# Linear attention and experts in one kernel: bias columns first, two steps moved, and the middle norm's root on ScalarE

## The chip, the cores and the metric

The kernel runs on all 8 cores of one Trainium2 chip. Each core has TensorE (PE, its weight loads shown as PEld), VectorE (DVE), ScalarE (ACT), GpSimd (POOL) and SyncE (SP), which run their own instruction queues and wait for each other by semaphores. The time is that of the slowest core, in microseconds (us) on the device.

## The reference

The input is `x`, 8 batches of 256 tokens with 128 channels; core i computes batch i. All cores share the weights.

```
mod = silu(c) @ wmod          # six rows of 128: sa, ca, ga, sb, cb, gb
ga, gb = sign * max(|.|, 0.25)
h = layernorm(x) * (1 + ca) + sa
x = x + ga * attention(h)     # 12 layers, 16 heads, no softmax: (q k^T) v, projection, residual
h = layernorm(x) * (1 + cb) + sb        # the middle norm
x = x + gb * moe(h)           # 8 experts, top 2 of the softmaxed gate, a * sigmoid(b), shared Wo
```

`bqkv` and `bproj` are the biases of the layers. Their `q` part and `bproj` are laid out as columns of one input, `b_cols` (128 x 24 values).

## The kernel before, in words

Attention without softmax is linear, so the kernel never carries the 256 tokens through the layers. It carries two 128x128 matrices: `t`, which says how the first normed input `w` maps to the current state, and `u`, which is `t` times the Gram matrix of `w`. Each of the 12 layers (`for layer in range(L)`, once in the text of each engine) makes `k`, `gv`, `q`, `gq` from them, `m = k^T gv` under a mask of the heads, `s` and `gs` from `m`, and adds the projection to `t` and `u`. After layer 11 a matrix `a` goes over the tokens, the middle norm follows, then a router and the experts: 14 units (7 experts by 2 halves of the tokens) in slots of PSUM, and the last expert in turned form.

The order of the work is written out by hand, one queue for each engine. The places that matter here:

- **Start.** SP issues the loads of `x` and of the weights. ACT issues `c_mod` (L584), `bkv_rows` (L586) and `bcol_sb`, the bias columns (L587). PE runs 8 matmuls on ones, waits for `silu_ready`, makes the modulation (`mod_bank`), spreads two rows of biases (`bank<-bkv_rows,ones`, 128x512), then sums the tokens (`ones_g_bank`, `bank<-w,ones`) and makes the Gram matrix. DVE computes `beta`, running sums of the projection biases (L742), then `u0_shift` (L746) and `u0_t` (L750) from the token sum. PE's first use of `u0_t` is `bank<-w_sb,u_t`. ACT copies `bq_mean` and `beta_mean` from the columns, then `ones_g` and `g_col`.
- **Gate row.** In layer 9 (`LAST - 2`), after the lost-bias matmul `bank<-bcol_sb,w_sb`, PE computes the row `ga` into `u_bank`, for which it waits until `u` has been copied out (`u_ready`). ACT copies it twice (L665, L666). In layer 10 the same is done for `gb` into the spare bank, copied by L647 and L648. In layer 11 the turning matmuls of the tokens (L318) write over the spare bank and wait for `gb_copied`.
- **Middle norm.** ACT squares and sums (L674) into `var2`. GpSimd raises to -1/2 (L225, shown as `rstd<-var,neg_half`). DVE copies `xc1` out of PSUM (L903), then scales the identity by the result (`rstd_diag`, L906), which PE multiplies with `xc1`.
- **Router and units.** DVE makes `h_t`, `h_lo`, then `x1` (L922), then `largest` and `below` of the logits. ACT makes the sigmoids of the scores (L693, L694) and of each unit (L688). DVE multiplies a unit's halves with the kept score (`gm`, L939), which frees its slot. The first step of a unit is its bias: a matmul `bank<-b_parts,sel_r` on PE, or, for the units in `BY_ACT`, a copy by ACT (L700) ahead of the sigmoid two units earlier.

All matmuls go through the helper at L315 and all turns through L318, so these lines are shared.

## Time and profile before

| | |
|---|---|
| median of 3 runs | 75.3 us (75.0, 75.3, 76.81) |
| profiled execution | 74.95 us |
| its span, slowest core (core 1) | 73.2 us |
| spans of the eight cores, 0 to 7 | 71.9, 73.2, 72.2, 72.1, 71.4, 71.9, 71.9, 71.5 us |
| PE busy, core 1 | 66.5 us, 91% of the span, 458 instructions |
| DVE, ACT, POOL busy | 43.6, 35.1, 40.9 us |

The span runs from the first to the last instruction of a core; the profiled execution's own time also holds what lies around it. Times in the rows count from the start of a core's span. "Idle before" names what an engine waited for; a row with `xN` merges N instructions. PE's share is of pipelined matmuls, and says that it is rarely without work, not how fast it is. An f32 matmul shows as two passes.

### The profile page before, as it was taken

What the parts mean: (1) busy time and instruction counts of PE and PEld (TensorE: products, weight loads), DVE (VectorE), ACT (ScalarE), POOL (GpSimd) and SP (SyncE); (2) the same over time, 40 slices, a digit from 0 to 9 for tenths busy, and PEclk for the clock granted to TensorE, in tenths of its full rate; (3) what the DMA queues carried; (4) which work ended last, traced back from release to release, by engine and by line L of the source; (5) the groups of instructions that cost most, each with busy time, mean ns of one, the idle gap of its engine ahead of it and who ended that gap; (6) DMA issues with size and microseconds to landing.
All of it is one profiled execution on the core that took longest, in us unless ns stands there. A gap on an engine that the chain in (4) does not pass through costs nothing.

```text
span 73.2 us, 1476 instructions; the slowest of 8 cores (71.4 to 73.2 us)
## 1 busy us (share of the span) xinstructions
PE 66.5 (91%) x458; PEld 60.4 (82%) x458; DVE 43.6 (60%) x167; ACT 35.1 (48%) x114; POOL 40.9 (56%) x72
## 2 busy tenths in 40 slices
PE   4999349999999999999999998989999999999960
PEld 4977249999999999999999998979857887889950
DVE  0063066154638255776868575864259999996660
ACT  0655040535442428396776864514422569667500
POOL 6227028006696663899999999000299009998000
PEclk9999995599999999999999999999999999999999
DMA  0987999999998999987500000000000000000002
GB/s 0 251 123 210 325 404 310 266 177 154 296 322 296 348 310 309 295 226 268 170 16 0 0 0 0 0 0 0 9 0 4 0 0 0 0 0 0 0 9 72
DMA packets 5114, 9.46 MB, mean 129 GB/s; under 512 B 1377, under 2 KB 2273, under 8 KB 4850
## 3 DMA queue, kind: packets, MB, share of 16 engines
q1 hardware_dynamic: 4672, 9.15, 43.5%
q10 hardware_dynamic: 434, 0.21, 1.0%
q8 instruction: 4, 0.07, 0.3%
q14 instruction: 4, 0.03, 0.1%
HBM read 9.23 MB, written 0.13 MB: 128 GB/s over the span
## 4 chain that ended last, share of the span: by engine, by line
PE 80%; DMA 10%; DVE 2%; issue 1%; POOL 1%; ACTq 1%; ACT 1%; DVEq 0%; POOLq 0%
PE bank L315 78%; DMA bcol_sb<-b_cols 10%; PE bank L318 1%; POOL bkv_rows L213 1%; ACT h_hi L683 1%; ACTq L586 1%; DVE u_t L750 0%; DVEq L45 0%; DVE u_shift L746 0%; DVE tu L777 0%; DVE gv L762 0%; DVE base L1010 0%; POOL ones L211 0%; DVE out_sb L1015 0%; DVE beta L742 0%
## 5 line engine op out<-in xcount | busy, mean ns | idle before, releaser
L252 POOL TENSOR_SCALAR gq_bias<-ones_g,bq_left 128x128 f32<-128x128 f32 x9 | 5.4, 600 | 8.7 <-ACT bq_left_mean L626 8.7
L755 DVE SCALAR_TENSOR_TENSOR k<-bkv_sb,bank 128x128 f32<-128x128 f32 x12 | 3.5, 288 | 10.9 <-PE bank L315 10.9
L248 POOL TENSOR_SCALAR gv_bias<-bkv_sb,g_col 128x128 f32<-128x128 f32 x11 | 6.6, 601 | 3.6 <-ACT g_col L614 3.6
L639 ACT ACTIVATE s<-bank 128x128 f32<-128x128 f32 x12 | 3.3, 277 | 10.9 <-PE bank L315 10.9
L255 POOL TENSOR_SCALAR u_bias<-ones_g,beta 128x128 f32<-128x128 f32 x10 | 7.6, 759 | 0.0
L315 PE MATMUL bank<-w_sb 128*128 128x256 f32 x22 | 7.2, 413 | 0.0
L315 PE MATMUL bank<-w_sb,tu 128*128 128x128 f32 x44 | 7.1, 282 | 0.0
L315 PEld LDWEIGHTS bank<-w_sb,tu 128*128 128x128 f32 x44 | 6.3, 199 | 0.3
L939 DVE SCALAR_TENSOR_TENSOR gm<-bank,kept,sig 128x256 f32<-128x256 f32 x14 | 6.2, 478 | 0.6 <-ACT sig L688 0.6
L315 PE MATMUL bank<-tu,w_sb 128*128 128x128 f32 x42 | 6.5, 275 | 0.0
L618 ACT ACTIVATE w_ahead<-bank 128x256 f32<-128x256 f32 x11 | 4.2, 383 | 4.4 <-PE bank L315 4.4
L688 ACT ACTIVATE sig<-bank 128x256 f32<-128x256 f32 x14 | 5.1, 380 | 2.1 <-PE bank L315 2.0
L315 PE MATMUL bank<-gv,k 128*128 128x128 f32 x24 | 5.6, 318 | 0.3 <-DVE gv L762 0.3
L315 PE MATMUL bank<-w_hi,h_hi 128*128 128x512 f32 x14 | 5.6, 402 | 0.2 <-ACT h_hi L683 0.2
L858 DVE TENSOR_TENSOR m<-bank,head_mask 128x128 f32<-128x128 f32 x12 | 3.5, 292 | 3.9 <-PE bank L315 3.9
L315 PE MATMUL bank<-w_hi,h_lo 128*128 128x512 f32 x14 | 5.6, 402 | 0.0
L309 POOL TENSOR_TENSOR acc<-acc,gm 128x256 f32<-128x256 f32 x8 | 5.6, 733 | 0.0
L315 PEld LDWEIGHTS bank<-tu,w_sb 128*128 128x128 f32 x42 | 5.6, 192 | 0.0
L315 PE MATMUL bank<-w_lo,h_hi 128*128 128x512 f32 x14 | 5.5, 394 | 0.0
L315 PEld LDWEIGHTS bank<-ones 128*128 128x128 f32 x20 | 4.1, 292 | 1.6 <-POOL ones L211 1.0
L315 PE MATMUL bank<-ones 128*128 128x128 f32 x20 | 4.3, 382 | 1.1 <-POOL ones L211 1.1
L282 POOL TENSOR_TENSOR w_lo<-w_sb,w_hi 128x512 fp32r<-128x512 f32 x4 | 5.1, 1268 | 0.0
(195 smaller groups left out, 185.8 us busy)
## 6 DMA issues: line engine op xcount, KB each, us to landing
w_sb<-w_layer SPq DMA_DIRECT2D x12, 320.0 KB, 9.5
w_sb<-w_t SPq DMA_DIRECT2D x2, 1024.0 KB, 17.5
bkv_sb<-b_kv SPq DMA_DIRECT2D x2, 512.0 KB, 10.9
b_wide<-b_sel SPq DMA_DIRECT2D x1, 1024.0 KB, 14.5
bkv_sb<-b_kv SPq DMA_DIRECT2D x1, 256.0 KB, 8.0
wmod_sb<-wmod_rest SPq DMA_DIRECT2D x1, 256.0 KB, 19.4
c_mod_sb<-c_mod ACTq DMA_DIRECT2D x1, 128.5 KB, 3.0
x_sb<-x SPq DMA_DIRECT2D x1, 128.0 KB, 3.2
```

Source lines behind the costliest of these rows:

```text
L248: nc.gpsimd.tensor_scalar(gv_bias[:, layer, :], bkv_sb[:, layer, SECOND], g_col[:], None, ALU.mult).then_inc(S["gv_bias_ready"], 1)
L252: nc.gpsimd.tensor_scalar(gq_bias[:, layer, :], ones_g[:], bq_left[:, layer:layer + 1], None, ALU.mult).then_inc(S["gq_bias_ready"], 1)
L255: nc.gpsimd.tensor_scalar(u_bias[:, layer, :], ones_g[:], beta[:, layer:layer + 1], None, ALU.mult).then_inc(S["u_bias_ready"], 1)
L282: nc.gpsimd.tensor_tensor(w1_lo[:, e, :], w1_sb[:, e, :], f32(w1_hi[:, e, :]), ALU.subtract).then_inc(S["low_by_pool"], 1)
L309: nc.gpsimd.tensor_tensor(acc[:, t], before, gm[:, e, t], ALU.add).then_inc(S["acc_step"], 1)
L315: return nc.tensor.matmul(dst, lhs_t, rhs, start=start, stop=stop, skip_group_check=True)
L618: nc.scalar.activation(w_ahead[:, layer % AHEAD, :], spare_bank[:, BOTH], ACT.Copy).then_inc(S["ahead_ready"], 1)
L639: nc.scalar.activation(s[:], s_bank[:, FIRST], ACT.Copy).then_inc(S["s_ready"], 1)
L688: nc.scalar.activation(sig[:, n % SLOTS, :], unit_slots[:, n % SLOTS, H:H1], ACT.Sigmoid).then_inc(S["sig_ready"], 1)
L755: nc.vector.scalar_tensor_tensor(out=k[:], in0=bkv_sb[:, layer, FIRST], scalar=1.0 / P, in1=k_bank[:, FIRST], op0=ALU.mult, op1=ALU.add).t ...
L858: nc.vector.tensor_tensor(m[:], m_bank[:, FIRST], head_mask[:], ALU.mult).then_inc(S["m_ready"], 1)
L939: nc.vector.scalar_tensor_tensor(out=gm[:, e, t, :], in0=unit_slots[:, n % SLOTS, 0:H], scalar=kept[:, t, e:e + 1], in1=sig[:, n % SLOTS, ...
```

## The change

Four edits, of which the last two touch several engines:

1. ACT issues the bias columns ahead of `c_mod` and `bkv_rows`. DVE computes `beta` behind `u0_t` and not ahead of `u0_shift`. ACT copies `ones_g` and `g_col` ahead of `bq_mean` and `beta_mean`.
2. PE computes the `ga` row into `m_bank`, in layer 9 right behind `gs`, without the wait for `u`; ACT copies it ahead of the bias columns of that layer; PE's `m` of layer 10 waits for these copies.
3. The middle norm's root: ACT takes `Sqrt` of the variance, DVE the reciprocal. A `Sqrt` on a dummy column in layer 10 loads the function's table early, a `Sigmoid` on a dummy column behind `h_hi` loads the other one again.
4. The two `x1` steps go from DVE to GpSimd, and unit 6's bias from PE to ACT (`BY_ACT`).

```diff
-    BY_ACT = (7, 9, 11, 13)
+    BY_ACT = (6, 7, 9, 11, 13)
...
-        ga_bank, a_bank, mod2_bank, wt_bank = u_bank, k_bank, gq_bank[:, 2 * P:2 * P + 2], spare_bank
+        ga_bank, a_bank, mod2_bank, wt_bank = m_bank, k_bank, gq_bank[:, 2 * P:2 * P + 2], spare_bank
...
-            pool.wait_ge(S["squared"], NT)
-            reciprocal_root(var2[:], rstd2[:], "rstd2_done")
...
+            pool.wait_ge(S["xc1_ready"], NT)
+            for t in range(NT):
+                nc.gpsimd.tensor_scalar(x1[:, t, :], xc1[:, t, FIRST], xc1[:, t, MEAN_COL:WIDE], None,
+                                        ALU.add).then_inc(S["x1_ready"], 1)
...
+                if layer == LAST - 1:
+                    pe.wait_ge(S["ga_copied"], 2)
                 mm(m_bank[:, FIRST], k[:], gv[:]).then_inc(S["m_done"], 1)
...
                     mm(gs_bank[:, FIRST], m[:], gq[:]).then_inc(S["gs_done"], 1)
+                if layer == LAST - 2:
+                    pe.wait_ge(S["wmod_in"], 16)
+                    mm(ga_bank[:, FIRST], silu_bc[:], wmod_sb[:, 0, :]).then_inc(S["ga_row_mm"], 1)
...
-                    if layer == LAST - 2:
-
-                        pe.wait_ge(S["u_ready"], LAST)
-                        pe.wait_ge(S["wmod_in"], 16)
-                        mm(ga_bank[:, FIRST], silu_bc[:], wmod_sb[:, 0, :]).then_inc(S["ga_row_mm"], 1)
...
+            act.dma_start(bcol_sb[:], b_cols).then_inc(S["bcol_in"], 16)
             act.dma_start(c_mod_sb[:], c_mod).then_inc(S["c_mod_in"], 16)
             act.wait_ge(S["rows_cleared"], 1)
             act.dma_start(bkv_rows[0:1, :], b_kv[0:2].rearrange("(o l) c -> o (l c)", o=1)).then_inc(S["bkv_rows_in"], 16)
-            act.dma_start(bcol_sb[:], b_cols).then_inc(S["bcol_in"], 16)
...
                 elif layer == LAST - 1:
+                    nc.scalar.activation(loaded[:, 0:1], ones[:, 0:1], ACT.Sqrt).then_inc(S["root_loaded"], 1)
                     act.wait_ge(S["gb_row_mm"], 1)
...
+            act.wait_ge(S["squared"], NT)
+            nc.scalar.activation(std2[:], var2[:], ACT.Sqrt).then_inc(S["std2_done"], 1)
...
+            nc.scalar.activation(loaded[:, 1:2], ones[:, 0:1], ACT.Sigmoid).then_inc(S["sigmoid_loaded"], 1)
...
-            dve.wait_ge(S["bcol_in"], 16)
-            nc.vector.tensor_tensor_scan(beta[:], ones[:, 0:L], bcol_sb[:, 1, :], 0.0, ALU.mult,
-                                         ALU.add).then_inc(S["beta_ready"], 1)
             dve.wait_ge(S["shift_ready"], 1)
             dve.wait_ge(S["ones_g_mm"], 1)
...
                                            op0=ALU.mult, op1=ALU.add).then_inc(S["u0_ready"], 1)
+
+            dve.wait_ge(S["bcol_in"], 16)
+            nc.vector.tensor_tensor_scan(beta[:], ones[:, 0:L], bcol_sb[:, 1, :], 0.0, ALU.mult,
+                                         ALU.add).then_inc(S["beta_ready"], 1)
...
                 nc.vector.tensor_copy(xc1[:, t, :], attn_dve[t][:, 0:WIDE]).then_inc(S["xc1_ready"], 1)
+            dve.wait_ge(S["std2_done"], 1)
+            nc.vector.reciprocal(rstd2[:], std2[:]).then_inc(S["rstd2_done"], 1)
...
-            dve.wait_ge(S["xc1_ready"], NT)
-            for t in range(NT):
-                nc.vector.tensor_scalar(x1[:, t, :], xc1[:, t, FIRST], xc1[:, t, MEAN_COL:WIDE], None,
-                                        ALU.add).then_inc(S["x1_ready"], 1)
```

The gate row on PE, layer 9 from `gq,m` (the matmul that makes `gs`) to the next layer's first matmul, `gv,k`. `bank<-w_sb` is the weights ahead, `bank<-bcol_sb,w_sb` the lost bias. Before:

```order
L315 MATMUL bank<-gq,m 128x128
L315 MATMUL bank<-w_sb 128x256
L315 MATMUL bank<-w_ahead,s 128x128
L315 MATMUL bank<-w_ahead,gs 128x128
L315 MATMUL bank<-s,w_sb 128x128
L315 MATMUL bank<-gs,w_sb 128x128
L315 MATMUL bank<-bcol_sb,w_sb 128x1
L315 MATMUL bank<-wmod_sb,silu_bc 128x128
L315 MATMUL bank<-gv,k 128x128
```

Now:

```order
L319 MATMUL bank<-w_sb,tu 128x128 x2
L319 MATMUL bank<-q,m 128x128
L319 MATMUL bank<-gq,m 128x128
L319 MATMUL bank<-wmod_sb,silu_bc 128x128
L319 MATMUL bank<-w_sb 128x256
L319 MATMUL bank<-w_ahead,s 128x128
L319 MATMUL bank<-w_ahead,gs 128x128
L319 MATMUL bank<-s,w_sb 128x128
L319 MATMUL bank<-gs,w_sb 128x128
L319 MATMUL bank<-bcol_sb,w_sb 128x1
L319 MATMUL bank<-gv,k 128x128
```

The row `wmod_sb,silu_bc` has gone from behind the lost bias to ahead of the weights ahead, six matmuls earlier.

The first table load on ACT, in layer 10, with the copies of the `gb` row (`raw_gates`, `gate_size`) that the turning matmuls wait for. Before:

```order
L639 ACTIVATE s<-bank 128x128 [waits s_done]
L642 ACTIVATE gs<-bank 128x128 [waits gs_done]
L647 ACTIVATE raw_gates<-bank 128x128 [waits gb_row_mm]
L648 ACTIVATE gate_size<-bank 128x128
L639 ACTIVATE s<-bank 128x128 [waits s_done]
L651 ACTIVATE w_t<-bank 128x256 [waits wt_mm]
```

Now:

```order
L643 ACTIVATE s<-bank 128x128 [waits s_done]
L646 ACTIVATE gs<-bank 128x128 [waits gs_done]
L650 ACT_TABLE_LOAD
L650 ACTIVATE loaded<-ones 128x1
L652 ACTIVATE raw_gates<-bank 128x128 [waits gb_row_mm]
L653 ACTIVATE gate_size<-bank 128x128
L643 ACTIVATE s<-bank 128x128 [waits s_done]
```

A table load and a dummy activation stand between `gs` and the two copies.

The middle norm on DVE. Before:

```order
L900 TENSOR_SCALAR one_cb<-mod 128x1 [waits mod2_copied]
L903 COPY xc<-bank 128x130 [waits attn_done] x2
L906 TENSOR_SCALAR rstd_diag<-ident,rstd 128x128 [waits rstd2_done]
L906 TENSOR_SCALAR rstd_diag<-ident,rstd 128x128
L910 TENSOR_SCALAR h_t<-bank,one_cb,mod 128x128 [waits z_turned,one_cb_ready]
```

Now:

```order
L910 TENSOR_SCALAR one_cb<-mod 128x1 [waits mod2_copied]
L913 COPY xc<-bank 128x130 [waits attn_done] x2
L915 RECIPROCAL rstd<-std 128x2 [waits std2_done]
L918 TENSOR_SCALAR rstd_diag<-ident,rstd 128x128 [waits rstd2_done]
L918 TENSOR_SCALAR rstd_diag<-ident,rstd 128x128
L922 TENSOR_SCALAR h_t<-bank,one_cb,mod 128x128 [waits z_turned,one_cb_ready]
```

The reciprocal stands behind both copies of `xc` and ahead of the scaled identity.

## Rows read from the trace of the kernel before

**Rows 1.** All cores: us from the first to the last instruction, mean granted clock.

```profile
core 1: 73.2 us, clock 0.977
core 3: 72.1 us, clock 0.999
```

**Rows 2.** Chain of waits, core 1: start us, us, what.

```profile
2.01 7.33 DMA bcol_sb<-b_cols
```

**Rows 3.** Timeline, core 1, start: start us, us, what [idle before].

```profile
0.81 0.43 ACTq L584 DMA_DIRECT2D c_mod_sb<-c_mod  x1
2.39 1.28 ACT L590 ACT_TABLE_LOAD   x1 [2.39 <-POOL bkv_rows L213]
5.14 1.10 PE L315 MATMUL bank<-bkv_rows,ones 128*128 128x512 f32 x2
6.87 0.39 PE L315 MATMUL bank<-w,ones 128*128 128x128 f32 x2
10.24 0.49 PE L315 MATMUL bank<-w_sb,u_t 128*128 128x128 f32 x2 [2.32 <-DVE u_t L750]
```

**Rows 4.** Stretch, core 1: us, busy PE PEld DVE ACT POOL, clock, DMA.

```profile
10.24:15.00 4.76, 4.76 (x24) 4.47 (x25) 1.79 (x7) 1.24 (x5) 1.95 (x5) 0.64 1.04 291
```

**Rows 5.** Timeline, core 3, start.

```profile
5.76 2.05 PE L315 MATMUL bank<-bkv_rows,ones 128*128 128x512 f32 x2
9.64 0.35 DVE L746 TENSOR_SCALAR u_shift<-bank,shift 128x128 f32<-128x128 f32 x1 [0.74 <-PE bank L315]
10.53 0.44 PE L315 MATMUL bank<-w_sb,u_t 128*128 128x128 f32 x2
```

**Rows 6.** Timeline, core 1, PE at the ends of layers 8 and 9.

```profile
41.11 0.39 PE L315 MATMUL bank<-gs,w_sb 128*128 128x128 f32 x2
41.33 0.28 PE L315 MATMUL bank<-bcol_sb,w_sb 128*128 128x1 f32 x2
41.52 0.46 PE L315 MATMUL bank<-gv,k 128*128 128x128 f32 x2
44.48 0.28 PE L315 MATMUL bank<-bcol_sb,w_sb 128*128 128x1 f32 x2
45.36 0.39 PE L315 MATMUL bank<-gv,k 128*128 128x128 f32 x2
```

**Rows 7.** Timeline, core 1, layers 10 and 11.

```profile
47.12 0.28 ACT L642 ACTIVATE gs<-bank 128x128 f32<-128x128 f32 x1
47.52 0.27 ACT L648 ACTIVATE gate_size<-bank 128x128 f32<-128x128 f32 x1
48.93 0.38 PE L318 MATMUL bank<-ident,w 128*128 128x128 f32 x2
```

**Rows 8.** Timeline, core 1, the middle norm.

```profile
52.61 0.72 POOL L225 TENSOR_TENSOR rstd<-var,neg_half 128x2 f32<-128x2 f32 x1 [6.93 <-ACT squares L674]
53.02 0.29 DVE L903 COPY xc<-bank 128x130 f32<-128x130 f32 x1 [0.15 <-PE bank L315]
53.37 0.52 DVE L906 TENSOR_SCALAR rstd_diag<-ident,rstd 128x128 f32<-128x128 f32 x2
```

**Rows 9.** Instructions of L985, core 1: duration ns min/median/max, start, form.

```profile
L985 DVE RECIPROCAL inv<-denom x1: 150/150/150, 63.0 to 63.0; 128x2 f32<-128x2 f32 x1
```

**Rows 10.** Timeline, core 1, router and expert units.

```profile
56.26 0.67 DVE L922 TENSOR_SCALAR x<-xc 128x128 f32<-128x128 f32 x2
57.52 0.22 ACT L693 ACTIVATE sig_up<-below 128x16 f32<-128x16 f32 x1 [1.90 <-DVE below L952]
59.17 1.66 DVE L939 SCALAR_TENSOR_TENSOR gm<-bank,kept,sig 128x256 f32<-128x256 f32 x4
59.95 0.40 PE L315 MATMUL bank<-b_parts,sel_r 128*128 128x512 f32 x1
60.14 0.60 ACT L700 ACTIVATE bank<-b_wide 128x512 f32<-128x512 f32 x1 [0.31 <-DVE gm L939]
60.87 0.42 PE L315 MATMUL bank<-w_hi,h_hi 128*128 128x512 f32 x1
```

More of the change, by code:

```diff
@@ L131, in adaln_attention_moe @@
         squares, var2, rstd2 = sb("squares", [P, NT, P + 1]), sb("var2", [P, NT]), sb("rstd2", [P, NT])
+        std2, loaded = sb("std2", [P, NT]), sb("loaded", [P, 2])
         xc1, x1, x1_bo = sb("xc1", [P, NT, WIDE]), sb("x1", [P, NT, P]), sb("x1_bo", [P, NT, P])
@@ L157, in adaln_attention_moe @@
             wp_gain_ready wp_sum_ready gain_ready
-            mod2_mm mod2_copied one_cb_ready wt_mm wt_ready a_done a_ready attn_done squared xc1_ready rstd2_done
+            mod2_mm mod2_copied one_cb_ready wt_mm wt_ready a_done a_ready attn_done squared root_loaded sigmoid_loaded std2_done xc1_ready rstd2_done
             diag_scaled z_turned h_hi_ready h_ready h_lo_ready x1_ready logit_mm route below_ready sig_scores
@@ L606, in _ @@
                                  ACT.Copy).then_inc(S["bkv_first_ready"], 1)
+            act.wait_ge(S["u0_shift_ready"], 1)
+            nc.scalar.activation(ones_g[:], ones_g_bank[:, FIRST], ACT.Copy).then_inc(S["ones_g_ready"], 1)
+            act.wait_ge(S["u0_ready"], 1)
+            nc.scalar.activation(g_col[:], gram_bank[:, P:P + 1], ACT.Copy).then_inc(S["g_col_ready"], 1)
             act.wait_ge(S["bcol_in"], 16)
@@ L610, in _ @@
             nc.scalar.activation(beta_mean[:], beta[:], ACT.Copy, scale=1.0 / P).then_inc(S["beta_mean_ready"], 1)
-            act.wait_ge(S["u0_shift_ready"], 1)
-            nc.scalar.activation(ones_g[:], ones_g_bank[:, FIRST], ACT.Copy).then_inc(S["ones_g_ready"], 1)
-            act.wait_ge(S["u0_ready"], 1)
-            nc.scalar.activation(g_col[:], gram_bank[:, P:P + 1], ACT.Copy).then_inc(S["g_col_ready"], 1)
             def copy_ahead(layer):
@@ L653, in _ @@
                     copy_lost(1)
+                if layer == LAST - 2:
+                    act.wait_ge(S["ga_row_mm"], 1)
+                    nc.scalar.activation(raw_gates[:, FIRST], ga_bank[:, FIRST], ACT.Copy).then_inc(S["ga_copied"], 1)
+                    nc.scalar.activation(gate_size[:, FIRST], ga_bank[:, FIRST], ACT.Abs).then_inc(S["ga_copied"], 1)
                 if layer == 4:
@@ L662, in _ @@
                     round_weights(2 * (layer - 5) + 1)
-                if layer == LAST - 2:
-                    act.wait_ge(S["ga_row_mm"], 1)
-                    nc.scalar.activation(raw_gates[:, FIRST], ga_bank[:, FIRST], ACT.Copy).then_inc(S["ga_copied"], 1)
-                    nc.scalar.activation(gate_size[:, FIRST], ga_bank[:, FIRST], ACT.Abs).then_inc(S["ga_copied"], 1)
             act.wait_ge(S["a_done"], 1)
```

## The prediction, written before the change was run

> **What bounds the kernel now.** I read the cores first, because the time is that of the slowest. Core 1 has 73.2 us, core 3 has 72.1 [rows 1]. The profiled execution took 74.95 us, so 1.75 us lie around the span. Then I read the chain of waits of core 1. It is PE nearly throughout, with one foreign piece: the 7.33 us from the issue of the bias columns to their landing at 9.34 [rows 2]. DVE needs them for `beta`, and what makes `u0` stands behind `beta` in DVE's queue.
>
> The timelines of two cores say what that wait is worth. On core 1 the matmul that makes the token sum begins its second half at 6.87 and is over at 7.26, and PE then idles 2.32 us until it starts on `u0` at 10.24 [rows 3]. The granted clock of the next stretch is 0.64, a mixture of 2.4 and 1.2 GHz [rows 4]: after that idle time the clock fell to the lower level. From `u0` to the end core 1 needs 73.2 - 10.24 = 62.96 us, core 3 72.1 - 10.53 = 61.57 us [rows 1, 3, 5]. So the lower level in layer 0 costs core 1 1.39 us.
>
> Core 3 is the other kind. The same 128x512 matmul takes 2.05 us there and 1.10 us on core 1 [rows 3, 5]: PE was still at the lower level, and ran half as fast until about 10 us. On it `u_shift` starts at 9.64 after 0.74 us of waiting for **PE**, not for the columns [rows 5]. The columns were no longer what it waited for. The end of core 3 is set by the slow pace at the start, and the change does nothing to that.
>
> **The change, part by part.** I take core 3, since it becomes the slowest once core 1 is mended.
>
> *Bias columns first; `beta` behind `u0`.* Core 1: token sum done at 7.26, then the two DVE steps, which with the launch of PE take 10.53 - 9.64 = 0.89 us on core 3, so `u0` reaches PE near 8.2 instead of 10.24. With no idle time before it the clock stays up. Core 1 would end at about 8.2 + 61.6 = 69.8 us. Core 3 gains nothing, since its `u_shift` waits for PE. The columns themselves, now first in their queue, should land before anyone reads them: `c_mod`, which was first there, had been through `silu` and two matmuls before 5.14 [rows 3]. On ACT, `bq_mean` and `beta_mean` go behind `ones_g` and `g_col`; both are read a microsecond after `u0` and cost nothing; their cover is the first matmuls on `u0`.
>
> The price is that `c_mod` goes second. An issue on this queue takes 0.43 us [rows 3], and the one put ahead of it moves it by about that. It starts `silu`, and that starts all work of PE. On a slow core PE is what everyone waits for, so the delay is passed on, less what the core regains if its clock rises at the same moment as before: 0.2 to 0.5 us, I take **+0.3**.
>
> *Gate row one place earlier (`ga`).* At the end of layer 8, PE goes from the lost-bias matmul to the next `gv,k` in 41.52 - 41.33 = 0.19 us. At the end of layer 9 it takes 45.36 - 44.48 = 0.88 us, because the gate row waits there for `u`, which it overwrites. The 0.69 us between them hold the matmul itself, 41.33 - 41.11 = 0.22 us a piece, and some 0.47 us of waiting [rows 6]. In its new place, another bank, it has nothing to wait for. ACT's two copies now stand before the bias copies and end about when the next layer's `m` wants the bank. Lower bound 0.3, upper 0.47; **-0.44**.
>
> *Root on ScalarE: two table loads.* A load takes 1.28 us [rows 3]. The first stands after `gs` of layer 10, which ends at 47.40, and ahead of the copies of the `gb` row, which ended at 47.79 and were needed by the turning matmuls at 48.93 only [rows 7]. Now: 47.40 + 1.28 + 0.2 for the dummy root + 0.39 for the copies = 49.27, and the turn at 49.39. The cover of 1.1 us is too short: **+0.46**. Behind the turn stand the `xc` products and the last `s`, so nothing absorbs it. Bounds 0.2 (the root overlapping the copies) and 0.6. ScalarE: Activation LUTs (the Trainium skill, section "Step-by-step: what each stage is for") says that a load takes about 2.7 us including the drain. By that page the turn would come 1.4 us later still and this term would be an estimated +1.9. The load in this kernel's own trace took 1.28 us with the next activation right behind it, so the sum goes by that row.
>
> The second load stands between `h_hi` and the router's sigmoids. ACT waited 1.90 us there for `below` [rows 10], and 1.28 + 0.2 = 1.48 fits, even with `below` half a microsecond earlier, up to 0.1. Nothing for it; if ACT were needed sooner it would cost up to 0.6.
>
> *Pow becomes Sqrt and reciprocal.* GpSimd's pow ended at 52.61 + 0.72 = 53.33, and `rstd_diag` began at 53.37. But DVE was copying `xc` until 53.02 + 0.29 = 53.31 anyway, waiting for PE [rows 8]. The root on ACT is done before that. The reciprocal is queued **behind** the copies and takes 0.15 us [rows 9], so `rstd_diag` begins at 53.4 to 53.53. The 0.72 us that vanish were hidden; **+0.07**, from 0 to 0.15.
>
> *`x1` to GpSimd; one bias more by ACT.* The two `x1` steps, 0.67 us, leave DVE ahead of the router [rows 10], so the first gate product comes about 0.55 us earlier, near 58.6. GpSimd has no use of its time there. Unit 6 loses its bias matmul, 0.23 us (four such spacings are 60.87 - 59.95 = 0.92 us). ACT's bias copy for it waits for that first product: 59.1 + 0.6 = 59.7, in time for 59.95. But the copy for unit 7, at 60.14 before, can start only behind it and a sigmoid and ends about 60.6, and its unit is due at 60.64 now instead of 60.87 [rows 10]. Most of the gain holds: **-0.15**, from -0.23 to +0.1.
>
> *The sum.* 72.1 + 0.3 - 0.44 + 0.46 + 0.07 - 0.15 = 72.34 us for core 3, with 1.75 around it 74.1 us. The profiled execution (74.95) is a little under the runs shown, 75.0 and 75.3 (the third, 76.81, I take as disturbed); I add 0.1. **Forecast 74.2 us**, 1.5% under the median of 75.3.
>
> **The rivals.** A measurement of this kernel can tell about 2% from no change, that is 73.8 and 76.8 us.
>
> *The start gains more.* If no core stays at the lower level as late as core 3 did, the slowest has `u0` between 9.7 and 10.1. With 61.57 behind it, 1.75 around it, the 0.1 and -0.06 from the middle terms the time is 73.1 to 73.5 us. For it: core 1 was at full pace by 5.14 [rows 3]. Against it: of eight cores one that is late is enough. Chance 0.30.
>
> *The clock rises later: slower than before.* `silu` comes 0.4 us later, while the warm-up matmuls end when they did. PE's gap between them grows, and a core which was to come up at 10 us comes up when layer 0 is half done. The price is that of the same work at the lower level, 1.39 us as on core 1: 74.2 + 1.39 = 75.6 us. It decides if the slowest core still shows 128x128 matmuls at twice their duration well after 11 us; from about 12.5 us on the result is above 75. Against it: from `silu` on PE has no gap on such a core. Chance 0.12.
>
> *The table loads bite.* If a load before `Sqrt` holds ACT for twice the row of the `Sigmoid` load, 2.56 us, the turn comes 1.28 us later still. The second place then needs 2.76 us of the 1.90, so the router's sigmoids and all units behind them are some 0.86 us late: 74.2 + 1.28 + 0.86 = 76.3 us. The page of the Trainium skill named above speaks for it. The row, whose next activation follows at once, speaks against it. Chance 0.04.
>
> *The columns come no sooner.* They land near 9 us since the queues, not their place, hold them. Then `q` and `t` of layer 0 wait on fast cores, but the slow ones look as forecast: 74.2 to 75.0 us. That `c_mod` was in use before 5.14 speaks against it. Chance 0.06.
>
> **The numbers.** The forecast holds 0.48, with a range of its own of 73.8 to 74.8 from the bounds of its terms. From 73.2 to 75.6 us all but the far ends of the first two rivals and the third are in, about 0.8 in all. Faster by over 2%: 0.32 (the first rival and the edge of the forecast); within 2%: 0.65; slower by over 2%: 0.03, since the rivals on that side are mostly of 1%.
>
> **What would show it.** The wait of DVE for the columns is gone and PE has no idle time over 0.3 us before `u0`, on all cores. The slowest core is one whose 128x512 matmul takes about 2 us. The granted clock from 10 to 15 us is not 0.64 anywhere. Before the turning matmuls of layer 11 PE waits about 0.4 us for ACT; in layer 9 the piece from lost bias to `gv,k` is 0.2 us. GpSimd's pow is gone without `rstd_diag` starting any earlier after `xc`. The router's `largest` starts right behind `h_lo`. The prediction is wrong if the slowest core ends in under 71.5 us (then the slow pace was not the floor), or if the gap before the turn is missing or above 1 us.

## The result and the profile after

The changed kernel takes **78.24 us** in the median (77.98 to 78.56, four executions), the kernel before beside it 75.59; the ratio is 1.037, with a 95% interval of 1.025 to 1.048. It is slower by about 2.7 us. The forecast was 74.2, its range 73.2 to 75.6: the time lies outside it, on the side to which I gave 0.03. The ratios of the experiments below leave slow executions out, of the kernel before mostly those with a core at 73 us or more, as core 1 in [rows 1]: they compare with executions of before at 73.8 to 74.9 us, where the median of all is 74.05 to 75.3.

The cores of the changed kernel's profiled execution (77.98 us), against [rows 1]:

```profile
core 1: 75.8 us, clock 1.000
core 3: 72.8 us, clock 0.977
core 4: 76.2 us, clock 0.953
```

Four cores have over 75 us, four 72.5 to 73.2. The chain of waits of the slowest, core 4 (start us, us, what):

```profile
1.27 7.29 DMA c_mod_sb<-c_mod
8.59 0.21 ACT sig_c L597
8.82 0.41 ACT silu_bc L599
9.27 40.42 PE bank L319 x302
```

The foreign piece of 7.3 us is still there as in [rows 2], and about as long. Only its name has changed: it was the bias columns, now it is `c_mod`. What hangs on it is different, however. Behind the columns stood only `u0`; behind `c_mod` stands all of PE's work.

The timeline of the same core (start us, us, what, [idle before]), to be laid beside [rows 3, 5]:

```profile
0.80 0.43 ACTq L588 DMA_DIRECT2D bcol_sb<-b_cols  x1
1.26 1.40 SPq L173 DMA_DIRECT2D w_sb<-w_layer  x3
1.27 0.47 ACTq L589 DMA_DIRECT2D c_mod_sb<-c_mod  x1
8.59 0.20 ACT L597 ACTIVATE sig_c<-c_mod_sb 128x1 f32<-128x1 f32 x1 [4.74 <-DMA c_mod_sb<-c_mod]
9.27 1.02 PE L319 MATMUL bank<-silu_bc,c_mod_sb 128*128 128x1 f32 x4 [4.65 <-ACT silu_bc L599]
10.15 2.05 PE L319 MATMUL bank<-bkv_rows,ones 128*128 128x512 f32 x2
14.03 0.35 DVE L752 TENSOR_SCALAR u_shift<-bank,shift 128x128 f32<-128x128 f32 x1 [3.02 <-PE bank L319]
14.87 0.49 PE L319 MATMUL bank<-w_sb,u_t 128*128 128x128 f32 x2
```

`c_mod` is issued 0.46 us later than before, as the prediction had it, but ACT gets it at 8.59, and its product reaches PE at 9.27; on core 3 of before that was 4.88. PE idles 4.65 us. DVE's wait for the columns is gone, as forecast; `u_shift` now waits for PE alone. `u0` starts at 14.87 instead of 10.53 [rows 5].

The same core in stretches: us, busy PE PEld DVE ACT POOL, granted clock, DMA share, GB/s, as in [rows 4]:

```profile
5.00:9.27 4.27, 0.00 (x0) 0.00 (x0) 0.29 (x1) 0.60 (x2) 1.41 (x4) 0.81 0.96 279
9.27:14.87 5.60, 5.60 (x20) 4.43 (x21) 1.17 (x6) 1.51 (x6) 0.00 (x0) 0.53 1.00 298
14.87:18.00 3.13, 3.13 (x23) 2.95 (x23) 1.88 (x8) 1.24 (x6) 1.95 (x5) 1.00 1.05 220
```

PE does nothing in the first stretch, the granted clock falls in it, and the work up to `u0` runs at the lower level nearly throughout (at 0.50 it would be 1.2 of 2.4 GHz all the way; the row has 0.53). The transfer engines are full all the while (0.96 to 1.05).

**All cores, from the same two views.** Landing counts from the issue on ACT's queue.

| | `c_mod` lands after | `silu` reaches PE | `u0` on PE | span |
|---|---|---|---|---|
| before | 2.9 to 3.6 us | 4.67 to 5.08 | 9.83 to 10.56 | 71.4 to 73.2 |
| changed | 4.7 to 7.3 us | 6.70 to 9.27 | 10.86 to 14.87 | 72.5 to 76.2 |

From `u0` to the end the changed kernel needs 61.3 to 61.6 us, before it was 61.5 to 61.6 on all cores but core 1. So the loss stands wholly ahead of `u0`.

**Behind the start** the kernel can be cut at the starts of single instructions. Each figure is the difference of two starts in the timeline of one core, and the median over eight cores. Nearly all pieces repeat to 0.02 us from core to core; only the first one has outliers (33.22 to 33.49 in the changed kernel, 35.12 on core 1 of before).

| stretch (us) | before | changed | changed, loads in the old order |
|---|---|---|---|
| `u0` to `gv,k` of layer 10 | 33.70 | 33.31 | 33.23 |
| to `gv,k` of layer 11 | 3.06 | 3.13 | 3.13 |
| to the turning matmuls | 0.52 | 0.89 | 0.89 |
| to `wp_wide,s` | 1.61 | 1.54 | 1.54 |
| to `rstd_diag` on DVE | 2.83 | 2.88 | 2.88 |
| to `rstd_diag,xc` on PE | 0.57 | 0.52 | 0.52 |
| to the first expert unit | 1.08 | 1.08 | 1.09 |
| first unit to first `gm` | 4.15 | 3.63 | 3.63 |
| first unit to the end | 18.21 | 18.13 | 18.10 |

The last two overlap; the others are a chain. From `u0` on, the change gains some 0.4 to 0.5 us in the layers, pays 0.3 to 0.4 back and gains 0.1 in the units. The rows for it, core 4, layers 9 to 11, answer to [rows 6, 7]:

```profile
46.38 0.39 PE L319 MATMUL bank<-wmod_sb,silu_bc 128*128 128x128 f32 x2
47.92 0.28 PE L319 MATMUL bank<-bcol_sb,w_sb 128*128 128x1 f32 x2
48.10 0.46 PE L319 MATMUL bank<-gv,k 128*128 128x128 f32 x2
50.23 1.28 ACT L650 ACT_TABLE_LOAD   x1
51.53 0.20 ACT L650 ACTIVATE loaded<-ones 128x1 f32<-128x1 f32 x1
51.79 0.27 ACT L653 ACTIVATE gate_size<-bank 128x128 f32<-128x128 f32 x1
52.12 0.44 PE L322 MATMUL bank<-ident,w 128*128 128x128 f32 x2 [0.20 <-ACT gate_size L653]
```

Lost bias to `gv,k` is 0.18 us where it was 0.88. The turning matmuls wait for the copies behind the table load. The middle norm and the router, against [rows 8, 10]:

```profile
56.14 0.29 DVE L913 COPY xc<-bank 128x130 f32<-128x130 f32 x1 [0.15 <-PE bank L319]
56.35 0.15 DVE L915 RECIPROCAL rstd<-std 128x2 f32<-128x2 f32 x1
56.54 0.52 DVE L918 TENSOR_SCALAR rstd_diag<-ident,rstd 128x128 f32<-128x128 f32 x2
58.75 1.28 ACT L693 ACT_TABLE_LOAD   x1
60.15 0.20 ACT L702 ACTIVATE sig_up<-below 128x16 f32<-128x16 f32 x1
```

`rstd_diag` starts 0.40 us behind the start of the last `xc` copy (0.35 before), and the second load ends just before the sigmoids are wanted.

### The profile page after: what moved, and what is told of

Read it like the earlier page. It is cut to its first block, busy times and chain, and to the rows that moved or that the text cites. A ratio compares the mean times of both kernels' runs of the same rounds, so it can differ in the third digit from the quotient of the medians.

```text
span 76.2 us, 1480 instructions; the slowest of 8 cores (72.5 to 76.2 us)
## 1 busy us (share of the span) xinstructions
PE 67.3 (88%) x457; PEld 60.7 (80%) x457; DVE 42.3 (55%) x166; ACT 38.2 (50%) x120; POOL 41.3 (54%) x73
## 4 chain that ended last, share of the span: by engine, by line
PE 80%; DMA 10%; ACT 4%; issue 1%; ACTq 1%; DVE 1%; DVEq 0%
PE bank L319 78%; DMA c_mod_sb<-c_mod 10%; PE bank L322 2%; ACT L650 2%; ACT h_hi L690 1%; ACTq L588 1%; ACT silu_bc L599 1%; DVEq L45 0%; ACT s L643 0%; DVE base L1018 0%; ACT gs L646 0%; ACT sig_c L597 0%; ACT loaded L650 0%; DVE out_sb L1023 0%; ACT gate_size L653 0%
## 5 line engine op out<-in xcount | busy, mean ns | idle before, releaser
L319 PE MATMUL bank<-w_sb 128*128 128x256 f32 x22 | 6.6, 381 | 0.0
L319 PE MATMUL bank<-silu_bc,c_mod_sb 128*128 128x1 f32 x4 | 1.0, 358 | 4.7 <-ACT silu_bc L599 4.7
```

What stands on the lines that cost most here:

```text
L319: return nc.tensor.matmul(dst, lhs_t, rhs, start=start, stop=stop, skip_group_check=True)
```

## Experiments

Theory at the outset: the whole loss is the place of `c_mod` in ACT's queue, and the rest of the change is worth what the table above says. The times are medians of four executions or more; "ratio" is against the kernel before, with its 95% interval.

### The order of the loads, alone and taken back

`a1_after_old_queue`, the changed kernel:

```diff
-            act.dma_start(bcol_sb[:], b_cols).then_inc(S["bcol_in"], 16)
             act.dma_start(c_mod_sb[:], c_mod).then_inc(S["c_mod_in"], 16)
             act.wait_ge(S["rows_cleared"], 1)
             act.dma_start(bkv_rows[0:1, :], ...).then_inc(S["bkv_rows_in"], 16)
+            act.dma_start(bcol_sb[:], b_cols).then_inc(S["bcol_in"], 16)
```

> The changed kernel with the old order of ACT's three loads (c_mod, bkv_rows, bcol_sb); beta stays behind u0_t, all else as changed. Theory (the whole loss is c_mod in second place): c_mod lands about 3 us after its issue on all cores again, u0 starts near 10.0 to 10.5 on the slowest core, the 61.4 us that the changed kernel needs from u0 to the end follow, and 1.78 lie around the span: 73.2 to 73.8 us. Rival (the edits behind the start cost something that hides behind the late start): 75.3 to 76.5. Second rival (the columns, again landing up to 9.3 us, now stop q or t of layer 0 on DVE): 74.5 to 75.3.

`a2_before_new_queue`, the kernel before, with the same four lines the other way round:

> The kernel before with nothing but the new order of ACT's three loads (bcol_sb, c_mod, bkv_rows). Theory: c_mod lands 4.7 to 7.3 us after its issue instead of 3.0, silu and PE start that much later, u0 near 14.9 on the worst core, and 61.6 + 1.75 us behind it: 77.8 to 78.4 us. Rival (the late c_mod comes from somewhere else in the change, or costs little by itself): 75.0 to 76.0.

Measured: **a1 74.15 us** (73.57 to 74.72, ratio 0.998, 0.993 to 1.003), `c_mod` landing 2.8 to 3.8 us after its issue; **a2 78.35 us** (77.98 to 78.59, ratio 1.061, 1.056 to 1.066), landing 4.8 to 7.1 us after. One moved line carries the whole loss, in both directions. a1 is above the expected 73.2 to 73.8: its slowest core had `u0` at 11.07, not by 10.5. By its ratio it is the same as before. By the medians of all executions it is 0.9 us shorter (74.15 against 75.02), probably because executions in which a core waits for the columns count there. In their old, late place the columns cost its two fastest cores 0.3 to 0.45 us in layer 0 and the five with a late `u0` nothing, since `beta` now stands behind `u0_t`. On core 4 `u0` starts at 8.07, and no columns stand ahead of it; core 1 of before had 10.24.

### What makes `c_mod` late

Three kernels move the issue of `c_mod` or of the weights, each by a wait for something that is there anyway. `a3_before_cmod_late` and `c1_before_behind_weights` are the kernel before, with the old order of the loads:

```diff
+            act.wait_ge(S["neg_half_built"], 1)          # a3; c1 has S["rows_cleared"] here
             act.dma_start(c_mod_sb[:], c_mod).then_inc(S["c_mod_in"], 16)
```

`a4_after_weights_wait` is the changed kernel, on SP's queue:

```diff
+            sp.wait_ge(S["c_mod_in"], 16)
             load_layer(0)
```

> The kernel before, its loads in the old order, but ACT waits for a memset of GpSimd (neg_half, over at 1.03 us) before it issues c_mod. So c_mod is still first on its queue, with an issue at about 1.1 to 1.2 us instead of 0.81. Theory P (what counts is whether it is issued ahead of the weights on SP's queue, 1.29 us): it shares the transfer engines with more of the weights and lands 4 to 7 us after its issue on several cores; 76 to 78 us. Theory Q (what counts is what stands ahead of it on its own queue): it lands 3 us after its issue as before, everything is 0.3 to 0.4 us later: 75.4 to 75.9 us.

> The kernel before, its three loads in the old order, but ACT waits for the memset of bkv_rows (over at about 1.5 us) before it issues c_mod. So c_mod is still first on its own queue, but its issue at about 1.5 us comes behind SP's issue of the first weights at 1.29. In the run with the shorter wait it was issued at 1.06 and landed 2.8 to 3.4 us later. Theory P (what counts is whether the weights on the other queue are issued first): it lands 4.5 to 7 us after its issue on most cores, silu and u0 as in the changed kernel; 77 to 78.8 us. Theory Q (what counts is the bias columns ahead of it on its own queue): it lands 2.8 to 3.6 us after its issue, and the time is 75.2 to 76.0 us.

> The changed kernel (bcol_sb first, c_mod second), but SP issues the first weights only when c_mod has landed. Theory P (c_mod is late because it shares the engines with the weights): it lands 2.3 to 3.2 us after its issue at 1.27 us, the weights of layer 0 come 2 to 3 us later than before, about 7 to 9 us, near the time of u0; 73.5 to 75.5 us. Theory Q (the many small pieces of the columns ahead of it on its own queue hold it): it still lands 5 to 7 us after its issue, and the time is 78 us or more.

| | issued | weights issued | ahead on its queue | lands after | time, ratio |
|---|---|---|---|---|---|
| a3 | 1.06 | 1.27 | nothing | 2.8 to 3.4 us | 75.02, 1.017 (1.010 to 1.023) |
| c1 | 1.52 | 1.27 | nothing | 5.6 to 6.9 us | 77.98, 1.054 (1.050 to 1.057) |
| a4 | 1.27 | after it landed | columns | 3.3 to 4.0 us | 74.94, 1.013 (1.010 to 1.017) |
| changed | 1.27 | 1.26 | columns | 4.7 to 7.3 us | 78.24, 1.037 (1.025 to 1.048) |

c1 against a3: issued 0.46 us later, and then about 3 us longer in landing, with nothing ahead of it on its own queue. What counts are the weights, then. a4 says the same from the other side: with the weights out of the way `c_mod` is in time though the columns are ahead of it. It takes 0.5 to 0.6 us longer than in a3. That is an estimate of what the columns ahead of it cost, no more, since a4 also has no weights beside it. Of the expectations, a3 met neither of its two in full: the landing was that of theory Q, the time 0.4 us under it. c1 came out as theory P; a4's time lies in the range of theory P, its landing is 0.1 to 0.8 us above that theory's.

The view of the transfer queues shows how. q1 is SP's queue, q10 is ACT's; packets, MB, busy share of 16 engines. From 2.5 to 4.0 us, core 3 of before, then core 4 of the changed kernel:

```profile
q1 hardware_dynamic: 251, 0.26, 77.8%
q10 hardware_dynamic: 139, 0.13, 32.9%
```

```profile
q1 hardware_dynamic: 105, 0.15, 92.0%
q10 hardware_dynamic: 51, 0.02, 4.9%
```

And core 4 of c1:

```profile
q1 hardware_dynamic: 86, 0.18, 115.6%
q10 hardware_dynamic: 1, 0.00, 0.2%
```

Before, nearly all of `c_mod` moves in this stretch, 0.13 MB. In the changed kernel 0.02 MB of ACT's queue move and the other 0.12 MB only between 4 and 9 us; on core 4 of c1, its slowest, one packet does. The weights are 320 KB a layer and three layers are issued by 2.7 us. What ACT issues behind them does not wait until they are through, though. Core 4 of c1 from 4 to 6 us:

```profile
q1 hardware_dynamic: 113, 0.25, 35.7%
q10 hardware_dynamic: 107, 0.10, 28.1%
```

Here the two queues move about a packet each in turn, and on the other cores of c1 too (92 to 121 of ACT's beside 95 to 133 of SP's). DMA: Bandwidth & Descriptors (the Trainium skill, section "Queues, rings and completion order") has each transfer engine take turns between its queues, a packet at a time. From 4 us on the rows agree with it. So `c_mod` behind the weights starts to move later, and then shares the engines with packets of 2.5 KB, where before it had moved all of its own by 4 us. Why only one packet of it moved up to 4 us on that core is open. A part is the way to the first packet (1.4 us from the issue on core 3 of before, 2.0 us here), and on other cores up to 46 packets moved between 3 and 4 us.

`e1_after_weights_just_behind` asked how sharp the order is: the changed kernel with

```diff
+            sp.wait_ge(S["rows_cleared"], 1)
             load_layer(0)
```

> The changed kernel, whole, with its order of the loads; only SP waits for the memset of bkv_rows (1.49 us) before it issues the first weights, so that they are issued at about 1.55 us instead of 1.26, just behind c_mod (1.27) and not beside it. Theory P1 (what counts is which of c_mod and the weights is issued first, within a few tenths): c_mod lands 3.0 to 3.8 us after its issue, as in the run where the weights waited for it, u0 at 9 to 11.7 us; 74.3 to 75.2 us. Theory P2 (what counts is how much of the weights is in the transfer engines in the microseconds after c_mod's issue; 0.3 us less of them changes little): it lands 4.5 to 7 us after its issue, 77 to 78.5 us.

Measured: 76.86 us (76.37 to 77.94, ratio 1.037, 1.028 to 1.045); `c_mod` lands 4.5 to 5.9 us after its issue. The time falls between the two expectations, nearer to the second (P2), and the landing lies in P2's range: with the columns ahead on its queue, a lead of 0.25 us over the weights, issued at 1.52, was not enough, where in a3 a lead of 0.21 us without them was. The queues of its core 0, from 2.5 to 4.0 us, and then ACT's queue from 4 to 9:

```profile
q1 hardware_dynamic: 116, 0.19, 80.8%
q10 hardware_dynamic: 158, 0.12, 43.1%
```

```profile
q10 hardware_dynamic: 18, 0.01, 3.7%
```

Here all but 18 packets of ACT's queue moved in time, and the load landed at 7.2 us nevertheless: it is there when its last packet is. That the 0.5 us which the columns take from it (a4 against a3) put its tail behind the weights again would explain the difference from a3. That part is argued, not shown.

### How much of it is the clock

`c2_after_more_warm_up`: the changed kernel, PE kept at work with warm-up matmuls until 7.2 to 8.5 us.

```diff
-WARM_UP, UNTIL_W, UNTIL_A = 8, 1, 1
+WARM_UP, UNTIL_W, UNTIL_A = 20, 1, 1
```

> The changed kernel with 20 warm-up matmuls on PE ahead of the wait for silu instead of 8. At 0.43 us each (low level) they last from 1.05 to 9.6 us, at 0.22 us each from about 4.5 on to some 7.1 us. Theory C (a good part of the loss is the clock, which is down since PE idles 2 to 4.8 us before silu): cores come up during the warm-up, the 128x512 matmul takes 1.1 us on all, u0 follows silu by 3.4 us instead of 5.6, near 12.5 us on the worst core; 75.5 to 76.3 us. Theory D (the loss is the delay alone, PE's work before silu changes nothing): the 128x512 matmul stays at 2.05 us on several cores, u0 near 14.5 to 15; 77.8 to 78.8 us.

Measured: **75.16 us** (74.9 to 75.56, ratio 1.018, 1.013 to 1.022), with `c_mod` late again (4.8 to 6.6 us after its issue, in the changed kernel 4.7 to 7.3). That is theory C, 0.3 us under its range. 3.1 of the 78.24 are back. Core 0:

```profile
1.05 6.17 PE L319 MATMUL bank<-ones 128*128 128x128 f32 x40 [1.05 <-POOL ones L212]
8.54 0.61 PE L319 MATMUL bank<-silu_bc,c_mod_sb 128*128 128x1 f32 x4 [1.32 <-ACT silu_bc L599]
9.01 1.10 PE L319 MATMUL bank<-bkv_rows,ones 128*128 128x512 f32 x2
11.91 0.49 PE L319 MATMUL bank<-w_sb,u_t 128*128 128x128 f32 x2 [0.23 <-DVE u_t L756]
```

From `silu` on PE to `u0` it takes 3.26 to 3.37 us on all cores, against 5.60 us on core 4 of the changed kernel. Of the 2.96 us by which `u0` comes sooner on the slowest core (11.91 against 14.87), 2.23 are this pace and 0.73 a `c_mod` that came sooner in this execution. But core 3 of before took 5.65 us too (4.88 to 10.53). So the clock does not make up the *difference* between these two cores, since both are at the lower level: that difference is the delay, 9.27 - 4.88 = 4.39 us at `silu` and 4.34 at `u0`. The slow pace is a cost both kernels have, 2.2 us on such a core, and a longer warm-up removes it in the changed kernel. In the kernel before it uncovers the wait for the columns (d2 below).

### The root, the table load and GpSimd

`c3_old_queue_pow` is a1 without the edit of the middle norm; GpSimd's pow is back. I put it behind the chain that makes the gains of the `gb` row:

```diff
-                    nc.scalar.activation(loaded[:, 0:1], ones[:, 0:1], ACT.Sqrt).then_inc(S["root_loaded"], 1)
...
-            nc.scalar.activation(std2[:], var2[:], ACT.Sqrt).then_inc(S["std2_done"], 1)
-            nc.scalar.activation(loaded[:, 1:2], ones[:, 0:1], ACT.Sigmoid).then_inc(S["sigmoid_loaded"], 1)
-            nc.vector.reciprocal(rstd2[:], std2[:]).then_inc(S["rstd2_done"], 1)
...
+            pool.wait_ge(S["squared"], NT)
+            reciprocal_root(var2[:], rstd2[:], "rstd2_done")
             pool.wait_ge(S["xc1_ready"], NT)
```

> The changed kernel with the old order of the three loads and without the edit of the middle norm: no Sqrt, no reciprocal, no table loads by hand, GpSimd's pow as before; the gate row, beta behind u0_t, x1 on GpSimd and unit 6 on ACT stay. By the segments of the changed kernel the first table load costs 0.37 us between the first matmul of layer 11 and the turning matmuls, of which 0.07 come back behind them, and the root itself gives 0.00 to 0.05. Theory: that comes back, L11 to turn is 0.52 again, turn to unit as before; 0.25 to 0.35 us under the kernel with the old queue alone (74.15): 73.8 to 73.9 us. Rival (x1 now queued behind pow on GpSimd is late for its readers, or something else was late next before the turn): the same 74.1 to 74.3 us.

Measured: 73.94 us (73.54 to 74.59 and once 82.36; ratio 1.000, 0.996 to 1.004). The turn came at 0.52 us again, as expected, but the product with `wp_wide` 1.99 us behind it instead of 1.54: layer 11 was 0.08 us *longer* than with the table load. That the time is close to the 73.8 to 73.9 expected is therefore luck: the gain it was to come from is not there. The rows, core 5 of c3:

```profile
48.09 0.52 POOL L297 TENSOR_TENSOR bo_gain<-bo_sb,gates 128x128 f32<-128x128 f32 x1
48.53 0.58 DVE L831 TENSOR_SCALAR wp_wide<-wp_gain,wp_wide 128x128 f32<-128x128 f32 x1
48.58 0.86 POOL L299 TENSOR_TENSOR wo_gain<-wo_sb,gates 128x128 f32<-128x128 f32 x2
49.25 0.46 PE L321 MATMUL bank<-wp_wide,s 128*128 128x130 f32 x2 [0.27 <-DVE wp_wide L831]
```

The step of DVE that PE waits for takes 0.58 us instead of 0.29, while GpSimd multiplies. In the kernel before, pow stood ahead of that chain and held it until after the norm; here nothing held it.

`d1_pow_first_warm10` puts pow back ahead of the chain. `c4_old_queue_pow_warm10` is c3 with `WARM_UP` at 10, which d1 has too.

```diff
+            pool.wait_ge(S["squared"], NT)
+            reciprocal_root(var2[:], rstd2[:], "rstd2_done")
             pool.wait_ge(S["gb_copied"], 2)
```

> As the kernel without the norm edit and with the old queue, but 10 warm-up matmuls instead of 8, so that PE has work until c_mod has become silu (4.7 to 5.3 us) on all cores. Theory C (the cores that stay at the low level until 10 us are those where PE had a gap before silu): u0 near 8.5 us on all cores instead of 10.4 to 11 on five of eight; 71.8 to 72.5 us. Theory D (which cores are late doesn't hang on that gap; cores 3 and 7 of the old-queue kernel had gaps of 0.1 and 0.2 us and were both late): u0 stays near 10.4 to 11, plus up to 0.5 us for the warm-up's own end at 5.3; 73.8 to 74.4 us.

> Old order of the loads, 10 warm-up matmuls, GpSimd's pow again and again AHEAD of the chain of the gb row (in the run without the norm edit it stood behind that chain, and turn to the product with wp_wide took 2.00 us instead of 1.61). Theory G (in that run bo_gain and wo_gain of GpSimd fell on VectorE's last step of wp_wide and doubled it, 0.58 instead of 0.29 us): here wp_wide takes 0.29, turn to wp_wide 1.61, and with the clock up on all cores 72.78 - 0.39 = 72.4 us. Rival (the gate row's gain is given back there by anything else): wp_wide's product is again 2.0 us behind the turn, 72.8 us.

Measured: **c4 72.78 us** (72.54 to 74.68, ratio 0.983, 0.980 to 0.986); **d1 73.16 us** (72.47 to 74.1; ratio 0.976, 0.957 to 0.996). Core 3 of d1:

```profile
47.07 0.29 DVE L831 TENSOR_SCALAR wp_wide<-wp_gain,wp_wide 128x128 f32<-128x128 f32 x1
47.50 0.46 PE L321 MATMUL bank<-wp_wide,s 128*128 128x130 f32 x2
```

0.29 us, and turn to product 1.61 on all cores: theory G holds for the rows. The time does not show it: the medians are 72.78 and 73.16, the latter even above the rival's 72.8. d1's executions are 72.47, 72.50, 73.83 and 74.1. In the traced one the columns cost two cores 0.9 and 1.2 us in layer 0 (34.12 and 34.42 us from `u0` to layer 10); that they decide the two long executions is likely, but no trace of those exists. SBUF — State Buffer (the Trainium skill, section "SBUF: two separate sides") says that VectorE, in some forms of its instructions, and GpSimd share a pair of ports that one instruction holds for its whole length while the other is fully blocked. The rows agree that the step is drawn out beside GpSimd's; whether it stood still or ran slower they do not tell: it grew by 0.29 us, while GpSimd's products took 0.52 and 0.43 us.

c4 answers the other question. With two more warm-up matmuls `u0` starts at 8.15 to 9.28 us on all eight cores; with eight, in c3, at 10.2 to 11.4 on six of them. Theory C was right on `u0`; the time of 72.78 is 0.3 us above its range. Its reason, the gap ahead of `silu`, is not shown: on five of the six late cores of c3 the rows name no idle time there, and core 6, which came up in time, has `silu` at 4.71 us just as cores 0 and 2, which did not.

`d4_load_behind_copies_warm10` is a1 with 10 warm-up matmuls, the first table load behind the copies, and GpSimd's chain held in another way:

```diff
-                    nc.scalar.activation(loaded[:, 0:1], ones[:, 0:1], ACT.Sqrt).then_inc(S["root_loaded"], 1)
                     act.wait_ge(S["gb_row_mm"], 1)
...
                     nc.scalar.activation(gate_size[:, SECOND], spare_bank[:, FIRST], ACT.Abs).then_inc(S["gb_copied"], 1)
+                    nc.scalar.activation(loaded[:, 0:1], ones[:, 0:1], ACT.Sqrt).then_inc(S["root_loaded"], 1)
...
+            pool.wait_ge(S["gain_ready"], 3)
             pool.wait_ge(S["gb_copied"], 2)
```

> The changed kernel with the old order of the loads, 10 warm-up matmuls, the first table load BEHIND the two copies of the gb row (ScalarE idles 2.23 us there before s of layer 11, the load and the dummy root need 1.48), and GpSimd's gb chain held until wp_wide is done. Theory: L11 to turn 0.52 again, turn to wp_wide 1.61, the rest as in the changed kernel, so 0.30 us less from layer 11 to the units than with the load ahead of the copies, and the same as the kernel with pow: 72.4 us. Rival (the load holds s of layer 11): the product with wp_wide comes 1.9 us or more behind the turn, 72.7 to 73 us.

Measured: **72.61 us** (72.29 to 72.92; ratio 0.977, 0.964 to 0.989), the best median of all. Core 3:

```profile
44.32 0.27 ACT L653 ACTIVATE gate_size<-bank 128x128 f32<-128x128 f32 x1
44.61 1.28 ACT L654 ACT_TABLE_LOAD   x1
45.73 0.38 PE L323 MATMUL bank<-ident,w 128*128 128x128 f32 x2
46.82 0.28 ACT L644 ACTIVATE s<-bank 128x128 f32<-128x128 f32 x1 [0.72 <-PE bank L320]
```

PE turns while the table is loaded, and ACT still waits 0.72 us for `s`. Both stretches are as expected, 0.52 and 1.61; the time is 0.2 us above the 72.4 expected. The load was never too long, it stood in the wrong gap. A small price stands at another place: GpSimd's products now fall on `rstd_diag` (0.67 us for its two steps instead of 0.52), first unit to first `gm` is 3.72 instead of 3.63 us, and from `u0` to the end it is 61.19 us where d1 has 61.09. Which of these causes the other is not shown.

### The columns, with and without the late `beta`

`d2_before_warm10` is the kernel before with `WARM_UP` at 10. `d3_before_beta_late_warm10` has that too, and `beta` behind `u0_t` and `bq_mean`, `beta_mean` behind `g_col` as well.

```diff
-            dve.wait_ge(S["bcol_in"], 16)
-            nc.vector.tensor_tensor_scan(beta[:], ...)
             dve.wait_ge(S["shift_ready"], 1)
...
                                            op0=ALU.mult, op1=ALU.add).then_inc(S["u0_ready"], 1)
+            dve.wait_ge(S["bcol_in"], 16)
+            nc.vector.tensor_tensor_scan(beta[:], ...)
```

> The kernel before with 10 warm-up matmuls and nothing else. Theory E (warm-up brings all cores up by 6 us, and then the columns become what u0 waits for, since beta stands ahead of u0_shift): u0 near 8.9 to 11.2 us, wherever the columns land (7.6 to 9.4) plus 0.9, with idle time of PE up to 2.3 us ahead of it and a clock that falls on some core; 74.0 to 75.5 us, no gain over before. Rival (the columns land early enough, warm-up alone is worth it): 72.6 to 73.2 us.

> The kernel before with 10 warm-up matmuls and beta behind u0_t (bq_mean and beta_mean behind ones_g and g_col), the loads in the old order, nothing else of the change. Theory E: u0 near 8.2 to 9.3 us on all cores, 61.55 behind it (+0.4 on cores where the columns land late and hold q or t of layer 0), 1.75 around it: 72.5 to 73.0 us. Rival (the late columns now hold q and t of layer 0 on DVE and the clock falls there): 74 us or more.

Measured: d2 75.22 us (73.64 to 75.76), no gain over the 75.31 of before beside it; `u0` at 9.18 to 11.24. d3 73.6 us (72.89 to 74.56; ratio 0.982, 0.963 to 1.001); `u0` at 8.15 to 9.57. Core 0 of d2:

```profile
9.79 0.18 DVE L742 TENSOR_TENSOR_SCAN beta<-ones,bcol_sb 128x12 f32<-128x12 f32 x1 [2.93 <-DMA bcol_sb<-b_cols]
10.66 0.49 PE L315 MATMUL bank<-w_sb,u_t 128*128 128x128 f32 x2 [2.30 <-DVE u_t L750]
```

PE is at full pace and then waits 2.30 us, what [rows 3] showed on core 1. So more warm-up alone is of no use here; the late `beta` alone, with eight warm-up matmuls, was not run. d3 is above the 72.5 to 73.0 expected and under the rival's 74: two of its executions have 72.9, two 74.3 and 74.56. In d3 some cores wait for the columns in layer 0 instead (core 0 has 36.85 us from `u0` to layer 10 against 33.70), so columns that land at 9 to 10 us remain what is late next.

`e2_pow_first_warm10_new_queue` tried to have both early: d1 with the columns first and the weights held as in e1.

> The kernel with pow ahead of the gb chain and 10 warm-up matmuls, but with the changed kernel's order of the loads and SP's weights held until the memset of bkv_rows. If P1 holds, c_mod lands by 4.3 to 5.1 us, inside the warm-up that ends at 5.3, and the columns are there by 3.5 us, so no core loses time in layer 0 to them: 72.2 to 72.7 us, without the 73.8 and 74.1 that the same kernel with the old order showed in some executions. If P2 holds: 74.5 to 75.5 us (late, but with the clock up).

Measured: 77.05 us (76.5 to 77.95, ratio 1.038, 1.030 to 1.045), worse than either expectation. On core 3 `c_mod` landed 3.2 us after its issue and the span was 69.8, among the shortest of all; on core 2 it was 7.1 us and 76.2. On core 2 the ten warm-up matmuls end at 5.69 us, PE idles 3.37 us, and from `silu` at 9.06 to `u0` the granted clock is 0.51.

## Why the prediction was wrong

**The step that failed** is the second paragraph on the bias columns: "An issue on this queue takes 0.43 us, and the one put ahead of it moves it by about that", priced at +0.3. At the issue this was right (0.46 us). At the landing it was up to 4.4 us, and about 4 on the time (78.24 against 74.15 in a1; a2 has 78.35 by this alone). PE passed the delay on whole, 4.39 us at `silu` and 4.34 at `u0`. I had taken the 3 us from issue to landing as a property of the load. It was a property of its place: ahead of SP's weights, by 0.48 us. [Rows 3] showed `c_mod` in 0.81 and in use by 5.14; [rows 2] showed a load of 12 KB, issued at 2.01, taking 7.33 us. Those two rows held the price. A load a tenth the size took more than twice as long, and the prediction explained it by place for the columns ("now first in their queue, should land before anyone reads them", which came true: 2.5 to 3.2 us) and did not apply it to the load that took over the worse place. The bounds of 0.2 to 0.5 us for this term had no row behind them for a load issued beside the weights; the nearest one was [rows 2], and its upper end would have been over 4 us.

**What bounds the kernel** was right in both parts. With the loads in the old order the cores that come up early have `u0` at 8.07 to 8.96 (forecast 8.2), and a slow start at half pace then sets the end. With the old order the kernel takes 74.15 us; 74.2 less the 0.3 of the failed term is 73.9. That this is so close is partly luck: the slowest core of a1 has `u0` at 11.07 us where the prediction had 10.53, and 0.24 us less behind it. One reading was loose and changes no term: between the token sum, over at 7.26, and the idle 2.32 us core 1 still ran the matmuls on `t`, until 7.92.

**The rivals.** "The clock rises later" was of the right sign and on the right engine, but counted only 0.4 us of delay; its 75.6 us was the end of the range. Its sign to look for, matmuls at half pace well after 11 us, is what core 4 shows, and the forecast's own sign, "PE has no idle time over 0.3 us before `u0`", is missing there: 4.65 us. The slow pace at the start, which the prediction took as given, can be removed as well: two more warm-up matmuls do it (c4, 72.78 us where c3 has 73.94). "The table loads bite" did not happen: both took 1.28 us, with the next activation 0.02 us behind or less.

**The other terms**, by the table of stretches:

- Gate row: forecast -0.44. Layer 9 gained 0.47 us, and 0.07 comes back right behind `gv,k` of layer 10: from its start to the next matmul it is 0.30 us, as in the layers before, where it was 0.22 behind the gate row. Together -0.40. The wait for the two copies costs nothing: they are over at 47.95 us, `gv,k` starts at 48.10.
- Table load in layer 10: forecast +0.46, "nothing absorbs it". The turn comes 0.37 us later (the rows name 0.20 of it as waiting for ACT), and 0.07 is absorbed behind it: +0.30 (a1 against d1, 0.89 + 1.54 against 0.52 + 1.61).
- Root: forecast +0.07. `rstd_diag` starts 0.05 us later behind the work ahead of it, its product 0.05 us earlier behind it: 0. The 0.72 us of pow were hidden, as the prediction said.
- `x1` and unit 6: the first `gm` comes 0.52 us sooner (forecast 0.55), the end 0.08 to 0.11 (forecast 0.15).

Together -0.2 us behind `u0`, where the prediction had -0.06: of no weight beside the first term.

## What to carry to other kernels

Read the time from issue to landing as a matter of place, not of the load alone. In this kernel a small load on one queue landed early only when it was issued before the bulk on the other queue, and with another small load ahead of it a lead of 0.25 us did not suffice (e1). A swap of two small loads moved the penalty to the one that went second. So ask first which of them starts the longest chain; the other's reader is moved behind in its own queue, as `beta` was. An engine that waits at the start needs filler work until its data is nearly there, and a table load belongs in a gap that was measured in the trace: ahead of two copies it cost 0.30 us, behind them nothing in that layer (d4).

## What the runs showed of the hardware

- A 128 KB load on ACT's queue landed 2.8 to 3.4 us after its issue when it was issued 0.21 us ahead of the weights on SP's queue (a3), and 5.6 to 6.9 us when it was issued 0.25 us behind them (c1). On the slowest core of c1 its queue moved one packet beside 86 of SP's from 2.5 to 4 us, and 107 beside 113 from 4 to 6 us.
- A load of 128 KB lands with its last packets: with 18 packets of its queue left over at 4 us it took 5.9 us (e1), where core 3 of before, with all of it moved by then, took 3.4.
- In the first 10 us of slow cores the granted clock stands at 1.0 in the stretches, while the same 128x512 matmul takes 2.06 us instead of 1.10. There the durations, not the clock column, tell the level. Core 3 of a1 (columns as in [rows 4]):

```profile
5.00:10.00 5.00, 5.00 (x19) 3.97 (x19) 1.42 (x7) 1.42 (x5) 1.78 (x4) 1.00 0.86 250
```

- Eight or ten warm-up matmuls decide at which level a core starts (six of eight cores late in c3, none in c4); why eight are not enough on some cores is open.
- A step of VectorE on 128x128 values took 0.58 us instead of 0.29 while GpSimd multiplied tiles in SBUF, and 0.29 again when it did not (c3, d1).
